# One attention and mixture-of-experts layer on one core: sums over keys in half chunks with routing one chunk behind, and row buffers for 32 groups

**Trace summary.** The page is one execution under the profiler, slowest core; times in us unless marked ns, Lnnn a source line. Parts: engine busy times, 40 slices in busy tenths (PEclk is TensorE's granted clock), DMA queues, the critical chain, the costliest instruction groups (busy, mean ns, idle before and its releaser), DMA issues.

```text
span 587.0 us, 12439 instructions
## 1 busy us (share of the span) xinstructions
PE 499.6 (85%) x3019; PEld 388.7 (66%) x3019; DVE 432.7 (74%) x2069; ACT 357.8 (61%) x868; POOL 354.9 (60%) x450
## 2 busy tenths in 40 slices
PE   8999999999999999999984579959998368888740
PEld 5877777777777778777763257747876256666530
DVE  5879788778887788888876357747877188888970
ACT  3757987567665766657652046646776257877740
POOL 1011157576566665766777776775777347767775
PEclk9999999999999999999997699989999769898855
DMA  5900000011001100010000565555431145555310
GB/s 171 276 12 1 1 18 30 29 37 33 20 24 39 38 25 23 29 39 32 29 29 29 138 150 141 152 149 139 110 95 52 41 127 148 139 147 144 107 45 0
DMA packets 54677, 43.85 MB, mean 75 GB/s; under 512 B 10825, under 2 KB 48409, under 8 KB 54608
## 3 DMA queue, kind: packets, MB, share of 16 engines
q1 hardware_dynamic: 44240, 25.44, 16.8%
q0 software_dynamic: 9216, 17.07, 8.9%
q10 hardware_dynamic: 1152, 0.54, 0.4%
HBM read 22.73 MB, written 22.35 MB: 77 GB/s over the span
## 4 chain that ended last, share of the span: by engine, by line
PE 52%; DVE 12%; SPq 11%; issue 10%; POOL 8%; DMA 3%; ACT 3%; POOLq 0%; ACTq 0%; DVEq 0%
PE value_sum L599 9%; PE turned L579 9%; POOL partial_rows L486 5%; SPq L346 5%; PE scores L499 5%; PE scores L501 4%; PE scores L500 4%; SPq L353 4%; PE work L608 2%; PE value_sum L501 2%; PE value_sum L499 2%; PE value_sum L500 2%; SPq L338 2%; DVE raw_max L1053 2%; DVE row_out L1339 2%
## 5 line engine op out<-in xcount | busy, mean ns | idle before, releaser
L446 POOL DMA_INDIRECT routed_rows<-x,place x128 | 125.7, 982 | 46.8 <-issue 33.7
L486 POOL DMA_INDIRECT out_dram<-row_out,row_in x80 | 78.7, 984 | 42.2 <-issue 25.1
L486 POOL DMA_INDIRECT partial_rows<-row_out,row_in x80 | 78.8, 984 | 31.0 <-issue 22.5
L1053 DVE TENSOR_REDUCE raw_max<-scores 128x1 f32<-128x1024 f32 x64 | 78.2, 1221 | 15.5 <-PE scores L501 14.9
L943 ACT ACTIVATE actT<-turned,g_cols 128x128 f32<-128x128 f32 x160 | 60.4, 457 | 41.6 <-PE turned L755 41.6
L825 ACT ACTIVATE probs<-scores,minus_max 128x1024 f32<-128x1024 f32 x64 | 72.1, 1127 | 9.6 <-DVE minus_max L1055 9.6
L579 PE MATMUL turned<-ident,probs 128*128 128x128 f32 x512 | 67.1, 274 | 2.7 <-ACT probs L825 2.5
L836 ACT COPY pT<-turned 128x512 f32<-128x512 f32 x64 | 37.4, 585 | 45.0 <-PE turned L579 45.0
L579 PEld LDWEIGHTS turned<-ident,probs 128*128 128x128 f32 x512 | 58.2, 141 | 10.0 <-ACT probs L825 5.1
L599 PE MATMUL value_sum<-pT,x_tok 128*128 128x512 f32 x128 | 60.2, 594 | 0.0
L499 PE MATMUL scores<-xT_hi,qT_hi 128*128 128x512 f32 x128 | 55.3, 432 | 0.2 <-DVE xT_lo L1005 0.2
(11 more groups left out here) (225 smaller groups left out, 1145.1 us busy)
## 6 DMA issues: line engine op xcount, KB each, us to landing
row_in<-routed_rows SPq DMA_DIRECT2D x160, 66.0 KB
partial_in<-partial_rows SPq DMA_DIRECT2D x80, 64.0 KB
x_tok<-in_L_attn_x_dram SPq DMA_DIRECT2D x8, 512.0 KB, 4.6
routed_rows<-x,place POOLq DMA_INDIRECT x128, 2.4
routed_rows<-pad_row SPq DMA_DIRECT2D x24, 66.0 KB
partial_rows<-row_out,row_in POOLq DMA_INDIRECT x80
out_dram<-row_out,row_in POOLq DMA_INDIRECT x80
partial_rows<-pad_row SPq DMA_DIRECT2D x16, 64.0 KB
```

Of the source, the lines that this page charges most:

```text
L446: pool.indirect_dma_start(routed[s], bass.IndirectOffsetOnAxis(ap=place[rows_buffer(C)][:, t, s:s + 1], axis=0), x1[rows_buffer(C)][:, t, ...
L486: pool.indirect_dma_start(target, bass.IndirectOffsetOnAxis(ap=index, axis=0), row_out[g % OUT_BUFFERS][:, t, :], None, bounds_check=size ...
L1053: then(dve.tensor_reduce(raw_max[:, b:b + 1], scores[b][:], AX.XY, ALU.max, negate=True))
```

**Old kernel.**

| | before |
|---|---|
| median time, 3 runs | 587.8 us (587.28 to 588.1) |
| profiled execution: time, span | 588.84 us, 587.0 us |
| mean granted TensorE clock | 0.932 |
| TensorE busy | 499.6 us, 85% |
| VectorE busy | 432.7 us, 74% |
| ScalarE busy | 357.8 us, 61% |
| GpSimd busy | 354.9 us, 60% |
| indirect scatters by GpSimd | 128 + 80 + 80, about 0.98 us busy each |

**Reference program.**

```python
def attention(x, w_q, b_q, w_k, b_k, w_v, b_v, w_out, b_out):      # x: [8, 1024, 128] float32
    q, k, v = (einsum('bsd,ed->bse', x, w) + b for w, b in (...))
    attn = softmax(einsum('bqd,bkd->bqk', q, k) / sqrt(128))
    return einsum('bqk,bkd->bqd', attn, v) @ w_out.T + b_out

def experts(x, Wr, br, W1, b1, g1, be1, W2, b2):                   # 16 experts, top 2
    probs = softmax(x @ Wr + br)
    topk_w, topk_idx = top_k(probs, 2);  topk_w /= sum(topk_w)
    h = gelu(layernorm(einsum('nc,ech->neh', x, W1) + b1, g1, be1), approximate=False)
    expert_out = einsum('neh,eho->neo', h, W2) + b2
    return sum(take(expert_out, topk_idx) * topk_w)

x = layernorm(x + attention(x, ...))
return layernorm(x + experts(x, ...))
```

**Patch.** The sums over keys are made for two tiles of queries (256 columns) at a time, in the order first half of keys, second half of keys, and each half is copied and used by itself. Attention rows of a chunk come right behind the next chunk's turns, and statistics, picks and places move with them; there are two `summed` buffers. GpSimd scatters both lists of chunk C-3 ahead of `scale(C-1)`. Behind the last chunk's turns only the second half of its sums is left. In the row part there are 32 row buffers, pads of the second list are issued after 8 groups of rows and not 12, all rows of phase two are issued without waiting for phase one's last deliveries, and partials follow. The last group of each phase delivers three tiles, not four.

```diff
+    HALF = CHUNK // 2
+    HW = HALF * P
-    ROW_BUFFERS, OUT_BUFFERS, PARTIAL_BUFFERS = 12, 3, 4
+    ROW_BUFFERS, OUT_BUFFERS, PARTIAL_BUFFERS = 32, 3, 4
-            summed = sb1("summed", [P, CHUNK, DE])
+            summed = [sb1(f"summed{i}", [P, CHUNK, DE]) for i in range(2)]
+        def sum_bank(C, a):
+            return turned[:, 0, 0:HW] if C == A and a == 1 else value_sum[:, a * HW:(a + 1) * HW]
+        def delivered_tiles(g):
+            return CHUNK - 1 if g % PHASE == PHASE - 1 else CHUNK
...
@@ sync
-            LEAD = 7
+            FIRST = 8
             await_scattered(0)
-            for g in range(ROW_BUFFERS):
+            for g in range(FIRST):
                 rows(g)
             pads(1, range(0, E, 4))
-            for g in range(ROW_BUFFERS, PHASE):
+            for g in range(FIRST, PHASE):
                 rows(g)
             await_scattered(1)
-            for g in range(PHASE, PHASE + LEAD):
+            for g in range(PHASE, GROUPS):
                 rows(g)
             sp.wait_ge(part_pad_in, 16 * E)
             for g in range(PHASE - OUT_BUFFERS, PHASE):
                 await_delivery(sp, g)
             for g in range(PHASE, GROUPS):
                 partial_rows(g)
-                if within(g + LEAD):
-                    rows(g + LEAD)
@@ gpsimd
-            for C in range(B):
-                if C % 2 == 0:
-                    low_inputs(C // 2 + 1)
-                scale(C)
-                if C:
-                    addresses(C - 1)
-                    scatter(C - 1, 0)
-                if 1 <= C < B - 1:
-                    scatter(C - 1, 1)
-                residual(C + 2)
-            scatter(B - 2, 1, range(0, 1))
-            scale(B)
-            addresses(B - 1)
-            scatter(B - 1, 0)
+            for C in range(1, CHUNKS):
+                if 3 <= C < A:
+                    addresses(C - 3)
+                    scatter(C - 3, 0)
+                    scatter(C - 3, 1)
+                if C < A:
+                    if C % 2:
+                        low_inputs((C + 1) // 2)
+                    residual(C + 1)
+                scale(C - 1)
+                if C >= B:
+                    addresses(C - 2)
+                    scatter(C - 2, 0)
+                    scatter(C - 2, 1, range(CHUNK if C == B else 2))
             scale(A)
-            addresses(B)
-            scatter(B, 0)
-            addresses(A)
-            scatter(A, 0)
-            scatter(B - 2, 1, range(1, CHUNK))
-            for C in (B - 1, B, A):
+            for C in (B, A):
+                addresses(C)
+                scatter(C, 0)
+            scatter(B - 1, 1, range(2, CHUNK))
+            for C in (B, A):
                 scatter(C, 1)
...
-                for t in range(CHUNK):
+                for t in range(delivered_tiles(g)):
@@ tensor
+            def weigh(C, a, h):
+                n, c = C // 2, C % 2
+                dst, cols = sum_bank(C, a), slice(a * HW, (a + 1) * HW)
+                pe.wait_ge(pT_ready[h], CHUNK * C + HALF * (a + 1))
...
+                for i in range(KH):
+                    ends = dict(start=(h == 0 and i == 0), stop=(h == 1 and i == KH - 1))
                     if h:
+                        mm = three_passes(dst, x_hi[n % 2][:, i, :], x_lo[n % 2][:, i, :],
+                                          pT[c][h][:, i, cols], pT_lo[c][:, i, cols], **ends)
                     else:
+                        mm = pe.matmul(dst, x_tok[n][:, i, :], pT[c][h][:, i, cols], **ends)
...
+            def sum_step(C, r):
+                if r >= 2:
+                    weigh(C, 0, r - 2)
+                elif C:
+                    weigh(C - 1, 1, r)
...
-            pe.wait_ge(rank_taken, B - 1)
-            attend(B, 0)
-            attend(B, 1)
-            weigh(A, 0)
-            weigh(A, 1)
-            rank_picks(B - 1)
-            weigh(A, 2)
-            weigh(A, 3)
             attend(A, 0)
+            weigh(A, 1, 0)
+            weigh(A, 1, 1)
+            rank_picks(B)
             attend(A, 1)
-            pe.wait_ge(rank_taken, B)
-            rank_picks(B)
@@ scalar: the copies of the sums by half chunk, normalise(C - 2) at the second tile of a chunk
@@ vector
             def route_step(C, r):
-                if r < 2 and C >= 2:
-                    attention_rows(C - 2, r)
-                if r == 2 and C >= 3:
-                    place_rows(C - 3)
-                if r == 3 and C >= 2:
+                if r % 2 == 0 and C:
+                    attention_rows(C - 1, r // 2)
+                if r == 1 and C >= 2:
                     pick_experts(C - 2)
+                if r == (2 if C >= B else 3) and C:
+                    statistics(C - 1)
...
+                    if r == 0 and 3 <= C <= B:
+                        place_rows(C - 3)
+                    if r == 2 and C >= B:
+                        place_rows(C - 2)
```

More of the change, by code:

```diff
@@ L64, in post_ln_moe_layer @@
     GROUPS = 2 * PHASE
-    ROW_BUFFERS, OUT_BUFFERS, PARTIAL_BUFFERS = 12, 3, 4
+    ROW_BUFFERS, OUT_BUFFERS, PARTIAL_BUFFERS = 32, 3, 4
     PLACE, TOKEN, GATE = D, D + 1, D + 2
-    assert CHUNK * PHASE <= P and 2 * E <= P and PHASE > ROW_BUFFERS
+    assert CHUNK * PHASE <= P and 2 * E <= P and GROUPS > ROW_BUFFERS > PHASE
     with ExitStack() as ctx, ExitStack() as late:
@@ L246, in post_ln_moe_layer @@
         B, A = CHUNKS - 2, CHUNKS - 1
+        def sum_bank(C, a):
+            return turned[:, 0, 0:HW] if C == A and a == 1 else value_sum[:, a * HW:(a + 1) * HW]
         def out_bank(C, a):
[L249 to L253, removed]
+            return scores[a][:, 0, :] if C == A else work[:]
         def rank_bank(C):
-            return scores[0][:, 1, :] if C in (B - 1, B) else work[:]
+            return scores[0][:, 1, :] if C == B else work[:]
         def rows_buffer(C):
             return {B: 2, A: 3}.get(C, C % 2)
+        def delivered_tiles(g):
+            return CHUNK - 1 if g % PHASE == PHASE - 1 else CHUNK
         def within(g):
@@ L274, in await_delivery @@
         def await_delivery(engine, g):
-            engine.wait_ge(delivered[g % OUT_BUFFERS], 16 * CHUNK * (g // OUT_BUFFERS + 1))
+            engine.wait_ge(delivered[g % OUT_BUFFERS],
+                           16 * sum(delivered_tiles(i) for i in range(g % OUT_BUFFERS, g + 1, OUT_BUFFERS)))
         def expert_registers(engine, name):
@@ L399, in scale @@
                 wait(pool, mask_ready, C)
-                pool.tensor_tensor(logits[:, :, 0:E], summed[:, :, D:DE],
+                pool.tensor_tensor(logits[:, :, 0:E], summed[c][:, :, D:DE],
                                    rstd[:, c, :].rearrange("p (t a) -> p t a", a=1).to_broadcast([P, CHUNK, E]),
@@ L581, in turn @@
                     mm.then_inc(turned_ready, 1)
-            def weigh(C, r):
+            def weigh(C, a, h):
                 n, c = C // 2, C % 2
-                if r == 0:
-                    for h in range(2):
-                        pe.wait_ge(pT_ready[h], CHUNK * (C + 1))
-                    pe.wait_ge(x_lo_ready, n + 1)
[L589 to L594, removed]
+                dst, cols = sum_bank(C, a), slice(a * HW, (a + 1) * HW)
+                pe.wait_ge(pT_ready[h], CHUNK * C + HALF * (a + 1))
+                if h == 0:
+                    if C == 0 and a == 0:
+                        pe.wait_ge(setup_dve, SETUP_DVE)
+                    if C < A or a == 0:
+                        wait(pe, attnT_copied, 2 * C + a)
+                else:
+                    pe.wait_ge(x_lo_ready, n + 1)
+                for i in range(KH):
+                    ends = dict(start=(h == 0 and i == 0), stop=(h == 1 and i == KH - 1))
                     if h:
-                        mm = three_passes(value_sum[:], x_hi[n % 2][:, i, :], x_lo[n % 2][:, i, :],
-                                          pT[c][h][:, i, :], pT_lo[c][:, i, :], **ends)
-                    else:
-                        mm = pe.matmul(value_sum[:], x_tok[n][:, k, :], pT[c][h][:, i, :], **ends)
-                if r == 3:
+                        mm = three_passes(dst, x_hi[n % 2][:, i, :], x_lo[n % 2][:, i, :],
+                                          pT[c][h][:, i, cols], pT_lo[c][:, i, cols], **ends)
+                    else:
+                        mm = pe.matmul(dst, x_tok[n][:, i, :], pT[c][h][:, i, cols], **ends)
+                if h:
                     mm.then_inc(values_ready, 1)
@@ L604, in attend @@
                 bank = out_bank(C, a)
-                pe.wait_ge(attnT_copied, C + 1)
+                pe.wait_ge(attnT_copied, 2 * C + a + 1)
                 for i in range(2):
@@ L634, in project_step @@
                 if j in (1, 5):
[L635 to L639, removed]
+                    wait(pe, attn_taken, 2 * (C - 1) + 1)
+                elif j == 3:
+                    wait(pe, attn_taken, 2 * C)
                 project(n, i)
             def route_step(n, j, C, projecting):
[L643 to L651, removed]
```

(89 more changed lines are left out.)

**Forecast.** It took TensorE to bound the kernel up to about 300 us and GpSimd phase one. Terms: 587.8 - 4 + 8.7 - 6 = 586.5 us, taken as 585.5 because the last scatters may overlap better; range 577 to 593.

**Outcome.** The kernel now needs 2.0% more time.

The change made the kernel slower: 600.4 us (median of 4 runs, 598.49 to 600.76) against 587.95 us (587.28 to 588.66), ratio 1.0203 with a 95% interval of 1.0183 to 1.0223. The profiled execution took 598.49 us, its span is 596.7 us. The profiled execution before took 588.84 us (span 587.0 us), so the traces are 9.7 us apart where the medians are 12.5 us apart, and account for 9.7 us of the loss.

A forecast was written before the change was run, and what follows sets the result against it.

The forecast's parts named there:

- The attention's end: Attention's end: routing one chunk closer behind brings GpSimd's last rstd from 318.68 to about 313.5 us, -5.5 us.
- Half-width sums, +1.5 us forecast: Attention sums split into 256 columns: little exposed loading, judged from 128-column transposes at 0.11 us each, +1.5 us.
- +8 us as the strongest way to slower: Attention sums: 384 half-width products at 0.14, not 0.11 us; beside the pad stall about 594 us; slower overall 0.34.
- +10 us for the pads: Phase one: pads behind 8 groups delay group 8's rows, so GpSimd loses about 14.5 us instead of 4.5.
- -1.3 us for a scatter less: Phase one: GpSimd makes one scatter less, -1.3 us.
- +8.7 us forecast: Phase one's term in the forecast sum: +10 us for the pad stall, -1.3 us for one scatter less.
- Phase two, -6 us: Phase two: resident rows land the second partial 2.6 us earlier, most of 3.3 us waits and one scatter go, -6 us.
- +2.7 us (8.7 - 6): Row part: phase one's +8.7 us and phase two's -6 us taken together.
- -4 us: Attention part (the forecast's "front"): +1.5 us for split sums and -5.5 us at its end, -4 us.

The follow-up runs named there:

- three edits: The whole change with the sum ahead of the rank product, pads behind 12 groups and two scatters to list one later: 588.3 us, ratio 0.9996 to the kernel before.

**Why the prediction was wrong.**

The forecast was 585.5 us, slightly faster, range 577 to 593 us; measured were 600.4 us against 587.95 us, 2.0% slower (1.83 to 2.23%).

**The main cause of the measured outcome is the order of work in two places.** In the last chunk of the attention, TensorE had a rank product (the matmuls that give each row its place among the rows of its expert), which waits for VectorE's picks, ahead of a sum that was ready; in the row part, the pads of the second list were issued ahead of the rows of group 8. With the sum put ahead of the rank product the kernel took 595.55 us, with the pads put behind 12 groups again 593.7 us, and with both, and two scatters that can wait moved behind those that can't, 588.3 us, where the kernel before took 588.8 us beside it (ratio 0.9996, 0.9977 to 1.0015). This is a balance of gains and losses: in the trace of this last kernel GpSimd's first scatter of phase one still comes 5.2 us later than before, 1.8 us of it by the attention's end, and the shorter row phases make up for it.

**The attention's end: the step that failed.** The prediction took routing one chunk closer behind the scores to bring GpSimd's last rstd from 318.7 us to 313.5 us, a gain of 5.5 us. It has no word on the last chunk's turns (TensorE's transposes of the exponentials, one for each tile), and so takes them to come as densely as before. That rstd started at 326.4 us. The step read the dependencies behind the last sum and never the queues ahead of it, although the change turns the order of sum and routing round for exactly this chunk (A), in lines that the diff above leaves out:

```diff
                     turn(s)
...
+                    if C == A:
+                        route_step(n, j, C, projecting)
+                        sum_step(C, r)
+                    else:
+                        sum_step(C, r)
+                        route_step(n, j, C, projecting)
```

TensorE idled 2.9 us in front of the rank product at 305.5 us, and behind this wait its granted clock was down, so that the products of the sum took 0.21 us each and not 0.12 us for the next 3 us. The sum held ScalarE's copy, which held normalise and the exponentials of the logits, and those held VectorE, which waited 4.9 us and then had the places to make ahead of the maximum of tile 63, the last. Its turn began at 314.3 us, against 301.3 us before. Not all of these 13.0 us is loss, as sums and attention rows are now made sooner: from the turn of tile 60 to that of tile 63 the kernel took 17.3 us, and 12.7 us before. With TensorE's order alone put right this stretch took 13.4 us, the last turn began at 310.3 us and the whole kernel gained 4.9 us: this link is shown, the wait and the clock behind it together. The Trainium skill, "TensorE: Matmul & The Clock Gate", section "Step-by-step: what each phase is for", says that TensorE pulls only weight loads ahead while the matmuls themselves stay in program order. The trace agrees: the ready sums start at 305.75 us, behind the waiting product.

GpSimd was a second queue of this kind. It idled 8.5 us until the statistics of chunk 14, with the scatters of chunk 13 queued behind its rstd, then made six scatters, 1.27 us apart, ahead of the last rstd, two of which went to the second list and were not needed for phase one. With those two put off the last rstd began at 324.7 us and the kernel took 599.4 us; by the intervals that gain is not shown alone, and in its trace the first scatter of phase one came no sooner (364.6 us against 364.1).

**The early chunks and chunk 14.** The prediction had no term for them. TensorE was busy 37.71 of the 40 us from 20 to 60 us, against 39.60 before, 1.9 us lost; and at 286.9 us, in chunk 14, it waited 1.5 us for the picks of a rank product, a wait that the kernel before has not. No run changed either alone. Between the turns of tiles 16 and 56 the change took 186.8 us and the kernel before 188.0 us, so the new order is no worse there.

**Half-width sums, +1.5 us forecast, and +8 us as the strongest way to slower.** The mechanism named for the slower side was wrong. With the split alone in the kernel before the time rose by 0.40% (0.16 to 0.64), 2.4 us, and a product of 256 columns takes 0.12 us against 0.23 us for 512. The forecast's +1.5 us lies inside that interval. The +8 us for 0.14 instead of 0.11 us does not come out of its own figures either: 384 products times 0.03 us are 11.5 us. The same section of the Trainium skill says that the next weights load while a matmul runs. The trace agrees: loads were busy 162.7 of 180 us from 100 to 280 us, against 139.9 before, with TensorE full in both.

**Phase one, +10 us for the pads and -1.3 us for a scatter less.** The mechanism was right and the size too large. GpSimd ran dry for 10.5 us ahead of the fifth group's delivery, where before it ran dry for 4.2 us ahead of the ninth: 6.3 us more, not 10. From first to last delivery phase one was 5.3 us longer, against +8.7 us forecast. The forecast had the four deliveries before the gap last to 39.5 us from the first row issue (taken from its register load on) and the next begin some 54 us behind it, for a gap of 14.5 us; its own 47 us for the rows and 6 us for their result would give 53 us and a gap of 13.5 us. Measured were 42.3 us, as the first came a microsecond later than in the kernel before and short gaps lay between them (in the kernel before too the first four had lasted to 40.7 us), and 53.1 us. The rows of group 8 landed at 44.6 us, not 47, but their result took 8.4 us and not 6. With the pads put back behind 12 groups there was no gap left and the whole kernel gained 6.7 us; that this is near 6.3 is in part chance, as phase one itself became 10.6 us shorter there and 3.8 us were lost elsewhere.

**Phase two, -6 us.** This was right: 0.6 us won between the phases and 4.8 us in phase two. GpSimd's waits for finished rows, beside the first, fell from 3.3 us to 0.6 us, and its 79 scatters then went in 101.3 us from the first's start to the last's, 1.30 us each, close to its own pace of 1.28 us.

**The sum.** For the row part the forecast was +2.7 us (8.7 - 6); alone it cost 0.56% (0.38 to 0.73), 3.3 us. That this is so near is in part luck: in its trace phase one was 4.5 us longer, phase two and the stretch ahead of it 3.8 us shorter, and 2.4 us came from a later first delivery that nobody had forecast. For the attention the forecast was -4 us; the kernel took 600.4 us, and 591.9 us with the row part alone, so it cost about 8.5 us (estimate from these two medians). That term is the miss. 4.9 us of it is shown to be the order of sum and rank product; the rest was not taken apart, the waits of the early chunks and of chunk 14, the split and GpSimd's queue being what the traces offer for it.

**What to carry to other kernels.**

When work is moved between in-order queues, the steady state says little about the last iteration: write out each engine's queue for the last chunk and look for an instruction that waits with ready work behind it, for a chain through the other engines, and a clock that falls behind the wait, can turn 3 us of it into more (here the edit was worth 4.9 us). Bulk issues that nothing needs soon (pads, the second list's scatters) belong behind the loads that feed the engine that bounds the next phase. Two orders in a queue can be told apart with one edit of one line each, and should be tried one by one before the change is judged as a whole.

**What the runs showed of the hardware.**

TensorE's granted clock fell from 2.4 to 1.2 GHz (1.00 to 0.50 in the profile) late in the attention or soon behind it in every profiled run, after TensorE had idled. In the kernel before it rose again and stayed up from 340 to 360 us; in the run with the row part alone, whose attention is the same, it fell a second time, to a mean of 0.75 in that stretch:

```profile
340.00:360.00 20.00, 17.78 (x104) 14.02 (x105) 12.87 (x79) 8.70 (x25) 11.80 (x13) 0.75 0.65 155
```

The first delivery came 2.4 us later there. The fall doesn't belong to the row part: of the eight profiled kernels seven show a spell of 7 to 14 us at 0.50 between 340 and 359 us, also the one that has only its sums split, and only the kernel before shows none. The lower the mean clock of that stretch, the longer the way from the last rstd to the first delivery:

| | clock, 340 to 360 us | last rstd to first delivery, us |
|---|---|---|
| before | 1.00 | 35.6 |
| sums split alone | 0.83 | 37.1 |
| change | 0.82 | 37.7 |
| row part alone | 0.75 | 38.0 |
| sum ahead of rank product | 0.74 | 38.3 |
| three edits | 0.74 | 39.0 |
| pads behind 12 | 0.69 | 39.3 |
| two scatters later | 0.66 | 39.9 |

So up to 4 us ahead of the first delivery go with the clock and not plainly with an edit. That the clock is the cause was not tested, and with one profiled execution of each kernel it cannot be told whether the kernel before lacks this spell by chance.
